# Turning the attention heads' sums with VectorE's 32 by 32 squares in place of TensorE transposes

## The edit

The stage "heads" leaves TensorE: VectorE turns the copied sums in squares of 32 by 32 (each head's 32 rows against 32 tokens), takes the reciprocal of the denominators, multiplies into the right half of each square of `normal`, and after each second group turns `normal` in squares back into a half of `oT`. The stage "turn_heads" is gone from TensorE and ScalarE. The features of `oT` then come in another order (two heads of neighbouring groups share a square), so the columns of the value weights and biases and the rows of the output weights are put in that order on the host, and `place` gives a head's position. `pre`, the normalised input of the fifth attention, lies in `hid` in place of `oT`. The table MERGE is new, for a list of stages that is shorter by two for each attention.

```diff
+def place(h):
+    return h // HT * HT + h % GRP * 2 + h // GRP % 2
...
 def tail_stages(b, a):
     yield "heads", b, a, NG - 1
-    yield "turn_heads", b, a, 0
-    yield "turn_heads", b, a, 1
...
 MERGE = {
-    "first": "022001141101110111001111444141110101111000111101101141110410111010111011011001141012222222222202"
+    "first": "244014414110101114110411110111101014414414141444141444114141104111110144140111004110110111000142"
...
-        o = sb("o", [P, TT, D])
+        turned = sb("turned", [P, TOK])
+        normal = sb("normal", [P, TOK])
...
+        pre = hid[:, 0:KT]
...
-        rec = sb("rec", [P, TT, GRP])
+        rec = sb("rec", [P, TOK // BLK])
...
 # TensorE
-                        at = (g * GRP + j) * VCOL
+                        at = place(g * GRP + j) * VCOL
...
-                elif kind == "heads":
-                    a, g = stage[2:]
-                    pe.wait_ge(*sums_kept.past(("sums", b, a, g)))
-                    bank = held["heads", b, a, g] = mx_bank()
-                    for i in range(TT):
-                        mm = pe.transpose(bank[:, i * P:(i + 1) * P], sums[:, g % 2, i * P:(i + 1) * P], eye[:])
-                    mm.then_inc(*mx_filled.mark(("heads", b, a, g)))
-                elif kind == "turn_heads":
-                    a, t = stage[2:]
-                    pe.wait_ge(*mx_drained.past(("heads", b, a, (t + 1) * NG // KT - 1)))
-                    pair = held["oT", b, a, t] = st_pair()
-                    for i in range(TT):
-                        mm = pe.transpose(pair[:, 0, i * P:(i + 1) * P], o[:, i, t * P:(t + 1) * P], eye[:])
-                    mm.then_inc(*st_filled.mark(("oT", b, a, t)))
...
 # ScalarE
-                        act.wait_ge(*mx_filled.past(("heads", pb, pa, (g - 2) % NG)))
+                        act.wait_ge(*row_step.past(("turned", pb, pa, (g - 2) % NG)))
...
-                elif kind == "turn_heads":
-                    a, t = stage[2:]
-                    act.wait_ge(*st_filled.past(("oT", b, a, t)))
-                    act.activation(oT[:, t], held["oT", b, a, t][:, 0], ACT.Identity) \
-                        .then_inc(*st_drained.mark(("oT", b, a, t)))
...
 # VectorE
                 elif kind == "heads":
                     a, g = stage[2:]
-                    dve.wait_ge(*mx_filled.past(("heads", b, a, g)))
-                    tile = held["heads", b, a, g].rearrange("p (i h c) -> p i h c", i=TT, h=GRP)
-                    if g:
-                        dve.wait_ge(*mx_drained.past(("heads", b, a, g - 1)))
-                    chain(dve.reciprocal(rec[:], tile[:, :, :, HD]), ("rec", b, a, g))
-                    w = GRP * HD
-                    dve.tensor_tensor(o[:, :, g * w:(g + 1) * w].rearrange("p i (h c) -> p i h c", c=HD),
-                                      tile[:, :, :, 0:HD], rec[:].unsqueeze(3).to_broadcast([P, TT, GRP, HD]),
-                                      ALU.mult).then_inc(*mx_drained.mark(("heads", b, a, g)))
+                    t, odd = divmod(g, 2)
+                    old = (b, a, g - 1) if g else (*before(b, a), NG - 1) if LOOP_NO[b, a] else None
+                    blocks = turned[:].rearrange("p (n c) -> p n c", c=BLK)
+                    shares = normal[:].rearrange("p (n c) -> p n c", c=BLK)[:, :, odd * HD:(odd + 1) * HD]
+                    dve.wait_ge(*sums_kept.past(("sums", b, a, g)))
+                    if old:
+                        dve.wait_ge(*row_step.past(("shares", *old)))
+                    chain(dve.transpose(turned[:], sums[:, g % 2]), ("turned", b, a, g))
+                    chain(dve.reciprocal(rec[:], blocks[:, :, HD]), ("rec", b, a, g))
+                    if old and not odd:
+                        dve.wait_ge(*row_step.past(("oT", old[0], old[1], old[2] // 2)))
+                    share = dve.tensor_tensor(shares, blocks[:, :, 0:HD],
+                                              rec[:].unsqueeze(2).to_broadcast([P, TOK // BLK, HD]), ALU.mult)
+                    share.then_inc(*row_step.mark(("shares", b, a, g)))
+                    if odd:
+                        if LOOP_NO[b, a] and not t:
+                            pb, pa = before(b, a)
+                            dve.wait_ge(*mx_filled.past(("add", pb, "a4", KT - 1) if pa == 4 else ("rows", pb, f"a{pa}", TT - 1)))
+                        dve.wait_ge(*row_step.past(("shares", b, a, g)))
+                        dve.transpose(oT[:, t], normal[:]).then_inc(*row_step.mark(("oT", b, a, t)))
...
+    for a in range(6):
+        square[f"v{a}"], square[f"o{a}"] = square[f"v{a}"][:, order], square[f"o{a}"][order]
+    for a in FOLDED:
+        outer[f"v{a}"] = outer[f"v{a}"][:, order]
...
+    for a in range(6):
+        vec[f"bv{a}"] = vec[f"bv{a}"][order]
```

More of the change, by code:

```diff
@@ L24 @@
 AHEAD = GRP + 2
+BLK = 32
 RING = 4
@@ L245 @@
 MERGE = {
-    "first": "022001141101110111001111444141110101111000111101101141110410111010111011011001141012222222222202"
[L247 to L275, removed]
+    "first": "244014414110101114110411110111101014414414141444141444114141104111110144140111004110110111000142"
+           "122222222222020222200022244000002242240022422000224222000222200242000",
@@ new lines @@
+    "01": "011110111011100112113221113011101221121101011110010211111012211132111001102101011212222202220002"
+           "222220002200200220002222020222022002220022022",
+    "10": "010012300110111301021210112101102121221132211110011211101011000011111001000110101011011011010102"
+           "1222222022020202002220002202002022202000022200222220220222002",
+    "11": "010110111010000211102121200122221101000010110102211101121101120112221111102101012212122211020110"
+           "100002021110201022222222222202022202220022202220220020022222022022000220000",
@@ new lines @@
+    "20": "011110101111010011211102121122122020112210011010211110011222200111120011212212221101202010101100"
+           "01100220010212222222222220222020220222000220220002220022222002222022",
+    "21": "023011230111021102211012111102111022110120010111000111131101011111211010001110101101100011201222"
+           "00022222002220202202220002022202202200222022022200222",
+    "30": "010012300110111301021210112101102121221132211110011211101011000011111001000110101011011011010102"
+           "1222222022020202002220002202002022202000022200222220220222002",
@@ new lines @@
+    "31": "010110111010000211102121200222020101002211233103332331112111121111233111321111022121222110202320"
+           "00022210222332211200101100211011021222222022020202002220002202002022202000022200222220220222002",
+    "40": "010110111010000211102121200222020101002211233103332331112111121111233111321111022121222110202322"
+           "000022210222332211200101100211011021222222022020202002220002202002022202000022200222220220222002",
+    "41": "010110230111300110201100111120111001112111121111211120011112001101010110211001200110101100012222"
+           "233222022022000022220002202022202000220022220202200022020200",
@@ new lines @@
+    "50": "011002130111300011201100111120111010112111121111211120011112001101010110222110012001101011000122"
+           "22233222022022000022220002202022202000220022220202200022020200",
+    "51": "011002130111000110212101121011011011010110001101000011110101021112110110101101101010101011003133"
+           "33333232333003333000333300003330300333020200300333330333323330",
+    "00": "011101111011010112113132211101111011011101110010111110001110011101011100011100133332322203333330"
+           "0333033033330003333000333000333330330333322223",
@@ L276 @@
+    "last": "011011011101000021100111210121121000110001110100001111010110211121101101010020110000011100110110"
+           "120022000000002000000",
 }
@@ L403, in target @@
         def target(b, tag):
-            return {"ctx": ncT, "pre": oT}.get(tag, xT[b % SLOTS])
+            return {"ctx": ncT, "pre": pre}.get(tag, xT[b % SLOTS])
         def source(b, a):
@@ L624, in _ @@
                         pe.wait_ge(sq_in[a], 16)
-                    src = (oT if a == 4 else x_next[s] if prefetched(b, a) else xT[s]) if m == "q" else source(b, a)
+                    src = (pre if a == 4 else x_next[s] if prefetched(b, a) else xT[s]) if m == "q" else source(b, a)
                     pe.wait_ge(*(input_of(b, a) if m == "q" else keys_of(b, a)))
@@ L744, in _ @@
                     if t == 0:
-                        pe.wait_ge(*st_drained.past(("oT", b, 4, KT - 1) if tag == "a4" else ("hid", b, 2, FT // 2 - 1)))
+                        pe.wait_ge(*(row_step.past(("oT", b, 4, KT - 1)) if tag == "a4" else
+                                     st_drained.past(("hid", b, 2, FT // 2 - 1))))
                     bank = held["add", b, tag, t] = mx_bank()
@@ L762, in _ @@
                         if i == 0:
-                            pe.wait_ge(*st_drained.past(("oT", b, int(tag[1]), KT - 1)))
+                            pe.wait_ge(*row_step.past(("oT", b, int(tag[1]), KT - 1)))
                     if tag[0] == "f":
```

(3 more changed lines are left out.)

## The program it belongs to

```python
a = jax.nn.softmax(s, axis=-1)
o = jnp.einsum('bhqk,bhkd->bhqd', a, v).transpose(0, 2, 1, 3).reshape(Bq, Lq, D)
return o @ wo + bo
```

## Where the time went without the edit

| | |
|---|---|
| time, median of 3 runs | 3678.9 us (3677.79 to 3679.34) |
| profiled execution: time, span | 3676.84 us, 3675.0 us |
| TensorE (PE) busy | 3594.9 us, 98% |
| VectorE (DVE) busy | 2355.5 us, 64% |
| ScalarE (ACT) busy | 2083.7 us, 57% |
| GpSimd (POOL) busy | 1140.6 us, 31% |
| granted TensorE clock | 0.996 of full |

### Its profile

The page is one execution under the profiler, slowest core; times in us unless marked ns, Lnnn a source line. Parts: engine busy times, 40 slices in busy tenths (PEclk is TensorE's granted clock), DMA queues, the critical chain, the costliest instruction groups (busy, mean ns, idle before and its releaser), DMA issues.

```text
span 3675.0 us, 56922 instructions
## 1 busy us (share of the span) xinstructions
PE 3594.9 (98%) x20572; PEld 1822.7 (50%) x20852; DVE 2355.5 (64%) x6039; ACT 2083.7 (57%) x2663; POOL 1140.6 (31%) x1053
## 2 busy tenths in 40 slices
PE   8999999999999999999999999999999999999998
PEld 5555545443554555544364555554436455455443
DVE  4765776655675586665677558665567855766556
ACT  2555565555555565655656546555575655655555
POOL 4322432222532242222253223222235322322222
PEclk9999999999999999999999999999999999999999
DMA  6312311212321231121232122112133212211111
GB/s 222 104 44 75 104 53 52 84 58 87 106 74 47 75 104 44 52 84 58 87 122 84 47 85 69 47 63 71 63 108 106 85 52 84 71 42 62 61 52 52
DMA packets 260119, 279.28 MB, mean 76 GB/s; under 512 B 25074, under 2 KB 251250, under 8 KB 255858
## 3 DMA queue, kind: packets, MB, share of 16 engines
q1 hardware_dynamic: 258308, 274.84, 22.9%
q10 hardware_dynamic: 1536, 0.79, 0.1%
HBM read 195.05 MB, written 79.69 MB: 75 GB/s over the span
## 4 chain that ended last, share of the span: by engine, by line
PE 92%; DVE 3%; ACT 2%; issue 2%; SPq 1%; DMA 0%; ACTq 0%; POOL 0%; DVEq 0%; POOLq 0%; another core or an unknown queue 0%
PE pv L711 16%; PE st L686 15%; PE mx L655 14%; PE mx L774 10%; PE mx L630 9%; PE st L738 9%; PE st L639 5%; PE mx L748 4%; PE mx L720 2%; PE mx L771 2%; ACT probs L834 2%; PE st L664 1%; PE st L784 1%; DVE mx L924 1%; PE st L727 1%
## 5 line engine op out<-in xcount | busy, mean ns | idle before, releaser
L834 ACT ACTIVATE probs<-st 128x1024 f32<-128x1024 f32 (+1 forms) x1344 | 1261.1, 977 | 643.4 <-PE st L686 401.1
L921 DVE TENSOR_REDUCE row_max<-mx 128x1 bf16<-128x512 f32 x2048 | 1293.9, 687 | 421.9 <-PE mx L655 271.3
L1005 POOL TENSOR_TENSOR qm<-q_high,own_rows 128x512 bf16<-128x512 bf16 x768 | 791.7, 1039 | 1643.6 <-PE mx L655 1033.1
L686 PE MATMUL st<-q_packed,k_packed 97*128 97x512 bf16 (+2 forms) x3072 | 810.5, 344 | 24.7 <-issue 9.2
L655 PE MATMUL mx<-k_high,qm 128*128 128x512 bf16 (+4 forms) x2792 | 797.2, 341 | 14.0 <-DVE row_max L924 2.8
L711 PE MATMUL pv<-probs,va 128*32 128x512 f32 (+2 forms) x6144 | 703.4, 531 | 8.9 <-ACT probs L834 6.9
L655 PEld LDWEIGHTS mx<-k_high,qm 128*128 128x128 bf16 x3072 | 281.9, 97 | 485.3 <-issue 116.2
L686 PEld LDWEIGHTS st<-q_packed,k_packed 97*128 97x128 bf16 (+1 forms) x3072 | 279.6, 98 | 402.9 <-ACT probs L834 122.9
L924 DVE CUSTOM_DVE_ANT_0 mx<-mx,tab 128x192 f32<-128x192 f32 (+4 forms) x1024 | 402.5, 443 | 108.1 <-PE mx L655 103.1
L738 PE MATMUL st<-xT,w1s 128*128 128x512 f32 x768 | 343.3, 593 | 1.9 <-ACT xT L863 1.5
L948 DVE TENSOR_TENSOR y<-mx,row 128x256 f32<-128x256 f32 x224 | 95.0, 424 | 345.1 <-PE mx L774 340.7
(11 more groups left out here) (93 smaller groups left out, 3525.3 us busy)
## 6 DMA issues: line engine op xcount, KB each, us to landing
k_packed<-k_parts_dram SPq DMA_DIRECT2D x576, 128.0 KB, 2.7
q_packed<-q_parts_dram SPq DMA_DIRECT2D x576, 128.0 KB, 2.7
q_parts_dram<-q_low SPq DMA_DIRECT2D x96, 256.0 KB, 2.1
k_parts_dram<-k_low SPq DMA_DIRECT2D x96, 256.0 KB, 2.1
q_parts_dram<-q_high SPq DMA_DIRECT2D x48, 256.0 KB, 2.1
k_parts_dram<-k_high SPq DMA_DIRECT2D x48, 256.0 KB, 2.2
w1s<-w_dram SPq DMA_DIRECT2D x12, 1024.0 KB, 5.0
w2s<-w_dram SPq DMA_DIRECT2D x12, 1024.0 KB, 7.2
```

The source lines that it names most:

```text
L686: mm = pe.matmul(flat[:, c:c + w], kk[:, k * P:(k + 1) * P], qq[:, q0:q1], start=True, stop=(k_kind == FULL))
L834: act.activation(dst[:, :, 0:w], held["scores", b, a, n, e][:, :, 0:w], ACT.Exp, scale=ATT_SCALE[a]) \
L921: ins = dve.tensor_reduce(top, scores, AX_X, ALU.max, negate=True)
L1005: pool.tensor_tensor(qm[:, h % RING], high["q"][s][:, h // HT], own_rows[:, h % HT:h % HT + 1].to_broadcast([P, TOK]), ALU.mult) \
```

## Measured

The kernel now needs 1.5% less time.

The changed kernel takes 3,623.3 us (3,622.1 to 3,625.1) against 3,678.4 us, each the median of four runs: 55 us less, ratio 0.985 with a 95% interval of 0.983 to 0.987. The forecast was 3,566 us and its range ended at 3,620. The gain is about half of the one forecast; with 2% as the line between the same and faster it counts as the same, to which the forecast gave a chance of 0.03.

What follows compares the result with a forecast made beforehand. The prediction took TensorE, busy 98% of the span, to bound the kernel throughout. From 3,679 us it took 125 for the transposes and added 12 of new waits, giving 3,566 us, between 3,530 and 3,620.

Steps and rivals of the forecast that it cites:

- TensorE bounds the kernel throughout: Whole kernel: TensorE is busy 98% of the span, and most of the chain that ended last runs over its matmuls.
- 1,152 transposes are worth 125 us: TensorE: 768 transposes of the sums and 384 of the shares go, at about 0.11 us each, saving 125 us.
- A turn costs 0.6 to 0.7 us, VectorE ends at 2,540 us: VectorE: 288 added turns of 128x512 float32 cost about 185 us, leaving it busy about 2,540 us in 3,560.
- The multiply stays at 0.43 us: VectorE: the multiply that forms the heads' shares keeps its time of 0.43 us, as the reciprocal keeps 0.25 us.
- I allow 12 us of new waits: Group turns hold VectorE 1.3 or 2 us while scores wait in three banks; the new order fills this but for 12 us.
- An average of 71% is no limit: VectorE: with the turns added it is busy 71% of the span, on average not the limit.
- The rival, a turn of twice the price and 3,727 us: Turns cost 1.3 us; 192 group turns each stall TensorE about 0.9 us, 173 us against 125 saved; chance of slower 0.06.

## Afterwards

### Why the prediction was right in its direction and wrong in its size

The main cause of the measured outcome: the change takes some 125 us of transposes from TensorE, and about 70 us of that come back, most of it as new waits for VectorE. TensorE's recorded idle time for VectorE rose from 11 to 57 us, 37 of the 46 us for the maxima. With VectorE's maxima taken over half of the columns in both kernels the change is worth 88 us in place of 55 (3,565.1 against 3,653.2 us).

- *TensorE bounds the kernel throughout.* Right for the average, not for each stretch. In the kernel before, TensorE was idle 10 us for VectorE's maxima, and halving them brought 25 us (3,653.2 us): they just kept up. With the order table of the kernel before in 12 of its 14 entries and no turns on VectorE at all, leaving the transposes out brought only 26 us (3,651.8 us), and TensorE then waited 32 and 16 us in all for the two kinds of maxima (row_max) at the matmuls that form their scores, where it had been 0.8 and 2.8 us.
- *1,152 transposes are worth 125 us.* Right as the time for which they hold TensorE. The timeline of the kernel before shows one group of four and the next matmul (start us, us):

```profile
1808.78 0.60 PE L720 MATMUL mx<-eye,sums 128*128 128x128 f32 x4
...
1809.22 0.60 PE L686 MATMUL st<-q_packed,k_packed 97*128 97x512 bf16 x2
```

  Four hold it for 0.44 us here. Over all 1,152 the median from one start to the next is 109 ns, 126 us in all. The mean duration, 274 ns each, would have said 316 us.
- *A turn costs 0.6 to 0.7 us, VectorE ends at 2,540 us.* Right: 0.70 and 0.71 us, and 2,576 us. The price was taken from another instruction over as many columns, the reduce from PSUM, so that it came so near is partly luck.
- *The multiply stays at 0.43 us.* Mis-sized: 0.52 us. It read PSUM and SBUF before and reads two tiles in SBUF now, and it ran long in cases that started while GpSimd worked; the scale, moved by the new order, is held too, 0.53 against 0.44 us. With GpSimd's subtraction (the third part of q and k) over 64 of 1,024 columns the kernel took 3,607.1 us, 16.2 us less; the same edit gave 5.6 us in the kernel before.
- *I allow 12 us of new waits.* This is the step that failed. The mechanism was named, VectorE held for 1.3 to 2 us while scores wait in three banks, but the 12 us were given without a working; what came back was some 70 us (125 less 55). Of these, 33 us went with maxima over half of the columns, which leave VectorE 1,980 us busy in place of 2,576; leaving out the turns alone also brought 33 us (3,590.6 us), by the same load as far as is known and so not to be added. About 11 us are put down to holds under GpSimd's subtraction. With half maxima and the shorter subtraction the kernel took 3,545.2 us. The kernel before was not run with both; if its two gains add (3,653.2 less 5.6), the distance is 102 us and some 23 us stay open. Part of the 70 us, at most some 15, is the clock and not a wait: the granted clock of the whole span fell from 0.996 to 0.992, 0.8% of 3,623 us lost in place of 0.4% of 3,675. That is an estimate which takes TensorE as busy in all of the slow time.
- *An average of 71% is no limit.* The average hid the stretches: the turns of the eight windowed attentions, a sixth of all, cost 14 of the 33 us (3,608.9 us without them), and the three stretches in which a new pair of sequences starts with its windowed attentions, with VectorE 80% busy, became 18 us longer (305.9 against 288.0 us) although 144 transposes had left them. TensorE was idle there for the maxima 23.9 us, against 0.4 before, and its granted clock fell from 0.98-1.00 to 0.93-0.97. With half maxima the stretches still take 286.1 us, against 284.2 in the kernel before with the same half maxima. By the trace TensorE is then idle there 11.6 us, mostly for maxima that stand behind turns, a multiply and scales, some of them held while GpSimd works; with the subtraction shortened as well the stretches take 279.2 us. What the other holds, the order of stages there and the lower clock cost was not tried alone.
- *The rival, a turn of twice the price and 3,727 us.* Its price did not come, its mechanism did, TensorE idle because the banks are not drained. A time like it came with the old order: with the turns in nearly the old order the kernel took 3,828.4 us, and TensorE was idle for VectorE 207 us. The gain hangs on the new order as much as on the freed TensorE.

### What to carry to other kernels

Work taken from the engine that is 98% busy brought its full price here only where the next engine had room in that same stretch (VectorE 60% busy: 3.0 us for 24 transposes; 80% busy: a loss); split the busy times by stretch before forecasting, and count as new waits what the second engine cannot take. Look for what stands in one piece ahead of the work that others wait for. Price pipelined matmuls by the distance from start to start. When work moves to another engine in a kernel with a fixed order of stages, the order has to be made anew: here it decided between a loss of 150 us and a gain of 55.

### What the runs showed of the hardware

- A VectorE turn of 128x512 float32 in SBUF took 698 to 711 ns in all 192 cases of the first turn, 70 of which started while a GpSimd operation ran. The multiply with both inputs in SBUF took 425 ns as a median and up to 1,440; 38 of 192 ran long, and all 38 started while a GpSimd operation ran. Eight others, which started in the last 0.13 us of a subtraction, took the usual time. In the kernel before, where one input was in PSUM, it took 424 to 426 ns in every case, 85 of them started while a GpSimd operation ran. The Trainium skill, "SBUF — State Buffer", section "Who interferes with whom", states that a VectorE instruction with two SBUF inputs contends with a GpSimd instruction that reads SBUF, and one with at most one such input, outside the 2-port modes, does not; the trace agrees for both.
- The scale of 128x256 float32, one SBUF tile and two columns of scalars, is held as well: 407 ns as a median, up to 2,348. By the same section of the Trainium skill tensor_scalar can enter a 2-port mode and then contend; the trace shows the holds, not the mode.
